# Second cross attention of an eight-core decoder: scores also made with the keys on the partitions, their maxima carried in contraction rows, and GpSimd's weight splits held until the queries are stacked

## The chip, the cores and the metric

One Trainium2 chip, all 8 cores. Each core computes 128 of the 1024 output rows (two batches of 512 rows, four cores for each batch) and repeats for itself what all 512 rows of its batch need. There is no traffic between the cores. The metric is the device time of the slowest core in microseconds. The kernel before takes 759.86 us, the median of 3 runs (752.95 to 760.67).

## The reference, cut to what matters

Six layers follow each other, each added to x: attention, cross attention and a mixture of experts, twice. Float32 everywhere. The change lies in the second cross attention, the fifth layer. Its queries are the 512 rows of x, its keys and values come from 1024 context rows: the first 257 are the image, the other 767 the text. Both parts have a softmax of their own, and the two results are added.

```
q = rms_norm(x @ q_w.T + q_b) * norm_q_w            # 16 heads of 32
k, v         = of ctx[257:], k_w, v_w, norm_k_w     # text
k_img, v_img = of ctx[:257], k_img_w, v_img_w, norm_k_img_w
attention(q, k, v) = softmax(q k.T / sqrt(32)) @ v
x = x + (attention(q, k, v) + attention(q, k_img, v_img)) @ o_w.T + o_b
```

## The kernel before

The program is written engine by engine: one function for each engine and stage (`x1_pe`, `x1_dve`, `x1_act`, `x1_pool`, `x1_sp` are the second cross attention, "X1"), called in order at the program's end. The order of each engine's work is the order of these calls; there is no planner. Engines wait for each other on counted semaphores: `mark` names a point, `when` waits for it, `fills` and `filled` say that a PSUM bank has been written, `frees` and `freed` that it has been read. `open_bank` takes the next bank of a ring and waits until its last content has been read. `keep_warm` puts matmuls of idle rows on TensorE.

Every float32 weight is split into a high part (a copy rounded to fp32r) and a low part (the difference), and a product is three fp32r matmuls for each block of 128 rows (`product`, line 443). The copies and differences of a weight, 128 x 2048 elements each, are lines 418 (copy), 425 (copy on ScalarE) and 432 (difference). `ON_POOL` names the weights that GpSimd splits; in X1 they are X1o (output weight of this layer), F1h0, F1h1, F1h2 and F1d0 (experts of the next layer, "F1"), in this order (`x1_pool`, line 2458). SyncE's queue loads them (line 378).

X1 starts when the layer before has been added to x (line 536). The keys were made long before and lie in a scratch array in memory. For four heads at a time, x1_sp_keys (line 2465) copies them into one of two buffers, `QS` and `KS`, stacked as 96 rows (high, low and high part of 32 dimensions, line 2476), three transfers of 512 KB; the queries are stacked to match in `XT` (high, high, low) by x1_query_rows (line 2362). So one matmul of 96 rows gives the full product. Sixteen heads are four groups m = 0 to 3; group 2 goes to the buffer of group 0 once head 3 has been used, group 3 to that of group 1 after head 7. Behind the transfers of group 2 the queue loads F1h1, behind those of group 3 F1h2.

For each head h, before the change:

- TensorE: scores with the 128 queries on the partitions and the 1024 keys along two banks (line 2297, two matmuls of 512 columns).
- VectorE: the minimum of each part, 767 and 257 columns (line 2400; the queries carry a minus sign, so it is the maximum).
- ScalarE: the exponential with that minimum as bias and a running sum (line 2453), a pair of instructions for each part.
- VectorE: one over the sum (line 2407), and the probabilities times that (line 2410, SBUF to SBUF, 767 and 257 columns).
- TensorE: eight transposes (line 460), so that the keys come to lie on the partitions; ScalarE copies them out (line 2426).
- TensorE, for two heads together: 18 matmuls of the values with the transposed probabilities (line 2321; a float32 matmul is two records in the trace) into one bank for all heads.

After the last head ScalarE and VectorE take the sums out in high and low part (lines 2456 and 2415) and the output product follows (line 443, then line 536). VectorE stacks two of a head's three query parts ahead of the loop for heads 0 and 1, and the parts of heads 2 and 3 after the first minimum (x1_query_lo).

The first attention of the network, "A0", has the form that the change brings to X1: scores in both orientations, the maxima of a pair of heads made negative and split in high and low part (a0_dve_minus, lines 821 and 823), turned by a short matmul (line 741), read out by ScalarE (line 894) and put into rows of the contraction, the exponential without a bias (line 906).

```
for i in range(NH + 2):
    if i + 2 < NH:
        x1_pe_scores(pe, i + 2)
    if i >= 3 and i % 2:
        x1_pe_values(pe, i - 3)
    if i < NH:
        x1_pe_turns(pe, i)
```

Of the kernel before, what the change touches and what calls it, by code (L numbers as in the profile page):

```python
# [22 lines left out]
P = 128  # L23
# [54 lines left out]
COL = dict(gb=0, ub=32, rb=64, img=72, txt=73, half=74, mhalf=75, mone=76, hm=77, iota=81, sel=89, ub1=100)  # L78
# [29 lines left out]
def decoder(nc, a, out, counts):  # L108
    with ExitStack() as ctx:
# [19 lines left out]
        VB = sbuf("VB", [P, 9, 512])  # L129
# [12 lines left out]
        small = sbuf("small", [P, 140])  # L142
# [8 lines left out]
        low = sbuf("low", [P, 2, NH])  # L151
        esum = sbuf("esum", [P, 2, NH])
        einv = sbuf("einv", [P, 2, NH])
# [24 lines left out]
        vflat = VB.rearrange("p a n -> p (a n)")  # L178
# [11 lines left out]
        K2S = [t[0:96, :, :].rearrange("p (i c) n -> p i (c n)", i=4) for t in (QS, KS)]  # L190
        Q2S = XT[0:96, 0, :, 0:S]
# [104 lines left out]
        def raw_place(chunk):  # L296
# [10 lines left out]
            if place >= 2:  # L307
                return place, VB[:, 4 * (place - 2):4 * (place - 1), :], f"F1h{before[-1]}" if before else None
            return place, RAW[:, place], f"F1h{before[-1]}" if before else LAST_HOMES[place]

        def slot_free(chunk):
# [11 lines left out]
            if F1_SLOTS[n] >= SLOTS:  # L323

                return "X1", "s", NH - 1 - 4 * (SLOTS + 1 - F1_SLOTS[n]), 1
# [1543 lines left out]
        def x1_dve_values(v, c):  # L1869
# [4 lines left out]
            dst = VB[:, tile + (kind == "text"), :]  # L1874
            v.wait_ge(*filled(key))
            v.wait_ge(*row_ready(name))
            ins = v.tensor_tensor(dst, bank(key), row(name), ALU.add)
# [251 lines left out]
        def a1_dve(v):  # L2129
# [11 lines left out]
            v.tensor_copy(own_mask[:], MR[:, 2, :]).then_inc(*mark("own_mask", 0))  # L2141
            x1_dve_rows(v, QJOB - 1)

            for i in range(NH + 1):
                if i < NH:
                    v.wait_ge(*filled(("A1", "s", i)))
                    v.tensor_reduce(low[:, 0, i:i + 1], bank(("A1", "s", i)), AX.X, ALU.min).then_inc(*mark("a1_low", i))
# [4 lines left out]
                if i:  # L2152

                    h = i - 1
                    v.wait_ge(*freed(("A1", "s", h)))
                    v.reciprocal(einv[:, 0, h:h + 1], esum[:, 0, h:h + 1]).then_inc(*mark("v_step", ("a1_inv", h)))
                    v.wait_ge(*when("v_step", ("a1_inv", h)))
                    v.tensor_scalar(a1_probs(h), a1_probs(h), einv[:, 0, h:h + 1], None, ALU.mult).then_inc(*mark("a1_probs", h))
# [11 lines left out]
        def a1_act(act):  # L2170
# [9 lines left out]
            for h in range(NH):  # L2180
# [5 lines left out]
                else:  # L2186

                    act.wait_ge(*when("own_mask", 0))
                act.activation(a1_probs(h), bank(key), ACT.Exp, bias=low[:, 0, h:h + 1], scale=-1.0,
                               accum_out=esum[:, 0, h:h + 1]).then_inc(*frees(key))  # L2190
# [86 lines left out]
        PAIR_RING, PT_RING2 = (2, 3, 0, 1), (4, 5, 7)  # L2277
        PARTS = [(0, slice(0, IMG)), (1, slice(IMG, SC))]

        def x1_probs(h):  # L2280
            return PB[:, h % 2 * 2:h % 2 * 2 + 2, :].rearrange("p a n -> p (a n)")
# [5 lines left out]
        def x1_pe_scores(pe, h):  # L2287
# [7 lines left out]
            for j in range(2):  # L2295
                key = ("X1", "s", h, j)
                pe.matmul(open_bank(pe, key, PAIR_RING), Q2S[:, i, m * P:(m + 1) * P],
                          K2S[m % 2][:, i, j * 512:(j + 1) * 512], start=True, stop=True).then_inc(*fills(key))

        def x1_pe_turns(pe, h):  # L2300
            pe.wait_ge(*when("x1_probs", h))
            for j in range(2):
                turn(pe, ("X1", "pT", h, j), x1_probs(h)[:, j * 512:(j + 1) * 512], PT_RING2)

        def x1_turned(h, j):

            return X[:, h % 4 * 2 - 4 + j, :] if h % 4 >= 2 else PB[:, 4 + h % 4 * 2 + j, :]

        def x1_pe_values(pe, first):

            key = ("X1", "acc")
            if first == 0:
                open_bank(pe, key, (6,))
            for h in (first, first + 1):
                for j in range(2):
                    pe.wait_ge(*freed(("X1", "pT", h, j)))
# [520 lines left out]
```

## Time and profile before

| | |
|---|---|
| median of the runs | 759.86 us (752.95 to 760.67) |
| profiled execution, span of the slowest core (core 1) | 755.2 us |
| spans of the eight cores | 745.2 to 755.2 us |
| what lies around the span | not shown by itself; the median is 4.7 us above the span |
| TensorE matmul busy, VectorE, ScalarE, GpSimd | 82%, 70%, 45%, 26% of the span |
| X1, from the sum of the layer before to its own sum (line 536) | 612.1 to 703.3 us, core 1 |
| its loop over the heads, first scores to last values | 633.3 to 698.0 us, core 1 |

The times in the rows count from the first instruction of the core. A line of an engine's timeline is: start, time, engine, line, operation, what is written and read with the shapes, how many in a row, and in brackets how long the engine stood before it and what released it. "PEclk" is the granted TensorE clock, 1.00 being the higher of its two levels.

### The profile page before, as it was taken

The numbers are of one execution on the slowest core, as the hardware profiler recorded it, in microseconds if no ns is written. First come the engines' busy times: TensorE is split into PE (matmuls) and PEld (weight loads), VectorE is DVE, ScalarE is ACT, GpSimd is POOL, SyncE is SP. The second block draws the span as 40 slices with busy tenths as digits, with TensorE's granted clock in tenths as the row PEclk, the third lists the DMA queues.
The fourth block names the chain that finished last, engine by engine and source line by source line (L and its number), as shares of the span: only waits on it lengthen the run. The fifth ranks groups of instructions, "written<-read, shape, count | busy, mean of one in ns | idle before, by whom it ended". The sixth has DMA issues, their size and how long they took to land.

```text
span 755.2 us, 9217 instructions; the slowest of 8 cores (745.2 to 755.2 us)
## 1 busy us (share of the span) xinstructions
PE 621.8 (82%) x3151; PEld 461.5 (61%) x3151; DVE 526.2 (70%) x822; ACT 341.3 (45%) x533; POOL 199.0 (26%) x145
## 2 busy tenths in 40 slices
PE   7977989999998986869998998503846994869998
PEld 3854545678876764658866776402724471657676
DVE  6884357546368684679988999558538559895494
ACT  5022457602233251478767777311214603856482
POOL 5742113303142143000123331061045007170000
PEclk8988789999999998989999999955977997999999
DMA  7478587232041366999999999560294343750742
GB/s 200 128 239 207 141 237 238 61 84 85 1 139 36 107 158 190 264 316 341 327 324 332 331 336 311 177 203 0 87 259 156 80 88 112 176 160 1 279 139 70
DMA packets 53366, 134.45 MB, mean 178 GB/s; under 512 B 7032, under 2 KB 27032, under 8 KB 43720
## 3 DMA queue, kind: packets, MB, share of 16 engines
q1 hardware_dynamic: 46856, 103.71, 46.9%
q0 software_dynamic: 4304, 26.22, 10.5%
q10 hardware_dynamic: 2160, 3.93, 1.4%
q8 instruction: 26, 0.43, 0.2%
q14 instruction: 20, 0.16, 0.1%
HBM read 112.93 MB, written 19.66 MB: 176 GB/s over the span
## 4 chain that ended last, share of the span: by engine, by line
PE 41%; DMA 19%; DVE 15%; issue 12%; ACT 4%; POOL 4%; SPq 4%; POOLq 0%; DVEq 0%; ACTq 0%
PE PSUM L443 26%; DMA RAW<-weights_in 6%; DMA Q<-weights_in,more_i 3%; PE PSUM L460 3%; DMA RAW<-weights_in,more_i 2%; PE PSUM L766 2%; DMA QS<-MR 2%; DVE WR L432 2%; POOL f_rows_in L1394 2%; DMA ROW<-weights_in,more_i 2%; PE PSUM L732 2%; DVE XT L470 1%; PE PSUM L754 1%; DMA f_rows_out<-PB 1%; DVE WR L418 1%
## 5 line engine op out<-in xcount | busy, mean ns | idle before, releaser
L443 PE MATMUL PSUM<-WR,XT 128*128 128x512 f32 (+1 forms) x744 | 179.6, 394 | 10.4 <-DVE XT L470 9.4
L443 PEld LDWEIGHTS PSUM<-WR,XT 128*128 128x128 f32 x744 | 137.3, 193 | 41.7 <-issue 13.7
L432 POOL TENSOR_TENSOR WR<-RAW,WR 128x2048 fp32r<-128x2048 f32 (+1 forms) x21 | 71.5, 3413 | 68.7 <-DVE WR L418 68.3
L443 PE MATMUL PSUM<-WR,SRC 128*128 128x512 f32 x336 | 85.2, 408 | 4.5 <-DVE XT L470 3.6
L460 PE MATMUL PSUM<-ident,PB 128*128 128x128 f32 x300 | 47.9, 296 | 47.3 <-DVE PB L517 29.2
L443 PEld LDWEIGHTS PSUM<-WR,SRC 128*128 128x128 f32 x336 | 64.2, 196 | 19.2 <-issue 6.1
L460 PEld LDWEIGHTS PSUM<-ident,PB 128*128 128x128 f32 x300 | 37.3, 150 | 58.3 <-DVE PB L517 30.6
L465 ACT ACTIVATE XT<-PSUM 128x512 fp32r<-128x512 f32 x49 | 27.7, 597 | 62.4 <-PE PSUM L460 61.5
L815 DVE TENSOR_REDUCE nmx<-PSUM 128x1 f32<-128x384 f32 (+3 forms) x48 | 28.1, 598 | 34.3 <-PE PSUM L733 33.9
L443 PE MATMUL PSUM<-XT,WR 128*128 128x512 f32 x168 | 41.6, 409 | 4.7 <-issue 4.7
L432 DVE TENSOR_TENSOR WR<-RAW,WR 128x2048 fp32r<-128x2048 f32 (+1 forms) x22 | 44.3, 2030 | 0.0
L443 PE MATMUL PSUM<-KS,XT 128*128 128x512 f32 x168 | 41.2, 394 | 2.5 <-DVE XT L470 2.5
L425 ACT ACTIVATE WR<-RAW 128x2048 fp32r<-128x2048 f32 x18 | 34.4, 1911 | 17.5 <-DMA RAW<-weights_in 11.6
L526 POOL TENSOR_TENSOR rs<-rs,small 128x1 f32<-128x1 f32 x19 | 12.9, 681 | 110.1 <-DVE rs L505 95.4
L443 PEld LDWEIGHTS PSUM<-XT,WR 128*128 128x128 f32 x168 | 33.1, 199 | 12.3 <-issue 5.3
L443 PEld LDWEIGHTS PSUM<-KS,XT 128*128 128x128 f32 x168 | 30.9, 188 | 10.2 <-issue 4.0
L470 DVE TENSOR_TENSOR XT<-PSUM,XT 128x512 fp32r<-128x512 f32 x49 | 32.2, 682 | 5.3 <-ACT XT L465 5.0
L906 ACT ACTIVATE PB<-PSUM 128x512 f32<-128x512 f32 (+2 forms) x48 | 24.5, 522 | 24.6 <-PE PSUM L755 24.3
L732 PE MATMUL PSUM<-KS,QS 128*128 128x128 f32 (+3 forms) x64 | 26.3, 462 | 6.2 <-DMA KS<-k_hl 5.4
L256 PE MATMUL PSUM<-idle_rows 128*128 128x512 bf16 x99 | 30.2, 458 | 1.2 <-DVE idle_rows L2618 1.2
L754 PE MATMUL PSUM<-QS,KS 128*128 128x512 f32 (+3 forms) x64 | 25.1, 431 | 5.5 <-DMA QS<-MR 5.5
L397 POOL DMA_INDIRECT Q<-weights_in,more_i x5 | 7.3, 1469 | 82.5 <-DVE WR L432 77.8
(297 smaller groups left out, 1265.1 us busy)
## 6 DMA issues: line engine op xcount, KB each, us to landing
RAW<-weights_in SPq DMA_DIRECT2D x36, 1024.0 KB, 8.3
Q<-weights_in SPq DMA_DIRECT2D x6, 1024.0 KB
CT<-ctxT_in SPq DMA_DIRECT2D x17, 256.0 KB, 4.7
AO<-weights_in SPq DMA_DIRECT2D x4, 1024.0 KB, 9.0
ROW<-weights_in SPq DMA_DIRECT2D x4, 1024.0 KB, 10.2
f_rows_in<-idle_rows SPq DMA_DIRECT2D x2, 1920.0 KB, 11.2
QS<-f_rows_in SPq DMA_DIRECT2D x15, 256.0 KB, 10.6
f_rows_out<-PB ACTq DMA_DIRECT2D x15, 256.0 KB, 8.1
```

The lines of the kernel that those rows point to most:

```text
L256: pe.matmul(PS[b], idle_rows[:, 0:P], idle_rows[:], start=True, stop=True)
L425: act.activation(slot_view(chunk)[:, 0, 0:blocks_of(chunk)], raw_place(chunk)[1], ACT.Copy).then_inc(*split_mark(hi_sem(chunk), chunk, None))
L432: eng.tensor_tensor(dst, raw_place(chunk)[1][:, :, cols], hi, ALU.subtract).then_inc(*split_mark(lo_sem(chunk), chunk, part))
L443: ins = pe.matmul(dst, lhs(l, kb), rhs(r, kb), start=first and kb == 0 and n == 0, stop=last and kb == blocks - 1 and n == 2)
L460: ins = pe.transpose(ps[:, g * P:(g + 1) * P], src[:, g * P:(g + 1) * P], ident[:])
L465: act.activation(dst, grid(bank(key)), ACT.Copy).then_inc(*mark("hi", key))
L470: v.tensor_tensor(dst, grid(bank(key)), hi.bitcast(F32), ALU.subtract).then_inc(*frees(key))
L732: pe.matmul(ps[:, first:first + n], QS[:, slot(x, jj), i * P:n], KS[:, slot(x, jj), 0:n], start=True, stop=False)
L754: pe.matmul(ps[:, cols], KS[:, slot(x, jj), k], QS[:, slot(x, jj), q], start=True, stop=False)
L766: ins = pe.matmul(bank(key)[64 * jj:64 * jj + 64, kt * P:S], V0[:, kt, 2 * x + jj, :], pb_slot(x, n)[:, score_cols(n, jj)], start=kt == 0, ...
L815: v.tensor_reduce(dst, src, AX.X, ALU.max).then_inc(*frees(key))
L906: act.activation(score_rows(n, pb_slot(x, n)), score_rows(n, bank(key)), ACT.Exp, scale=A0_SCALE).then_inc(*frees(key))
```

## The change

Both forms of the scores are now made. The old one (`x1_pe_max`) serves the minima alone; its two banks are free once VectorE has read them. The minima of a pair of heads are negated and split (`x1_dve_minus`), turned by one short matmul (`x1_pe_rows`) and copied by ScalarE into rows 96 to 103 of the stacked queries (`x1_act_rows`); in the stacked keys rows 96 to 103 hold zeros and ones that choose the head and the part (`x1_act_parts`, eight copies at the stage's start, from `key_sel`). The new scores (`x1_pe_scores`) have the keys on the partitions: eight matmuls of 128 columns and 104 rows for each head. Their exponential (`x1_act_exp`) is what the value matmuls read. Each head's values have a column of ones (`V2`, 33 wide), so the sums come with them; the division is done after the sums have been turned back, for four heads at a time (`x1_act_sums`, `x1_pe_back`, `x1_dve_out`), and the finished 128 x 512 result is turned once more for the output product. The transposes of the probabilities, their copies, and the two multiplications by the inverse sum for each head are gone.

VectorE now stacks all its query parts first, and GpSimd waits for them (`query_lo`, 3) ahead of X1o's split. The transfers of group m wait for the new scores of head 4m - 5 instead of the old ones.

```diff
+        MAX_RING, KQ_RING, ROW_RING, SUM_RING, BACK_RING = (0, 1), (2, 3, 4), (5,), (6,), (7,)
+        def x1_pe_rows(pe, p):
+            key = ("X1", "mt", p)
+            pe.wait_ge(*when("x1_ms", p))
+            pe.matmul(open_bank(pe, key, ROW_RING)[96:P, 0:P], MSX[:, p % 2, :].bitcast(F32), ident[:],
+                      start=True, stop=True).then_inc(*fills(key))
+        def x1_pe_scores(pe, h):
+            if h % 2 == 0:
+                pe.wait_ge(*freed(("X1", "mt", h // 2)))
...
+            for c in range(2):
+                ps = open_bank(pe, key, KQ_RING)
+                for n in range(4):
+                    kt = 4 * c + n
+                    ins = pe.matmul(ps[:, n * P:(n + 1) * P], K2S[m % 2][:, i, kt * P:(kt + 1) * P],
+                                    Q2S[:, i, m * P:(m + 1) * P], start=True, stop=True)
...
+            x1_pe_max(pe, 0)
+            x1_pe_max(pe, 1)
+            keep_warm(pe, KQ_RING, 5)
+            x1_pe_rows(pe, 0)
+            x1_pe_max(pe, 2)
+            keep_warm(pe, KQ_RING, 2)
+            early, late = range(0, 5), range(5, len(STEPS1))
+            for p in range(PAIRS + 1):
+                if p < PAIRS:
+                    x1_pe_scores(pe, 2 * p)
+                    if 2 * p + 3 < NH:
+                        x1_pe_max(pe, 2 * p + 3)
+                if p:
+                    x1_pe_values(pe, p - 1, early)
+                if p < PAIRS:
+                    x1_pe_scores(pe, 2 * p + 1)
+                    if 2 * p + 4 < NH:
+                        x1_pe_max(pe, 2 * p + 4)
+                    if p + 1 < PAIRS:
+                        x1_pe_rows(pe, p + 1)
+                if p:
+                    x1_pe_values(pe, p - 1, late)
+                if p >= 3 and p % 2:
+                    x1_pe_back(pe, p // 2 - 1)
+            x1_pe_back(pe, KB - 1)
+            keep_warm(pe, MAX_RING, 5)
+            pe.wait_ge(*when("x1_out", KB - 1))
+            turn(pe, ("X1", "oT"), OUT1, KQ_RING)
...
+        def x1_dve_low(v, h):
+            for part, cols in PARTS:
+                v.tensor_reduce(lowx[:, h, part:part + 1], x1_scores(h)[:, cols], AX.X, ALU.min).then_inc(
+                    *frees(("X1", "s", h, part)))
+        def x1_dve_minus(v, p):
...
+            v.tensor_scalar(parts[:, 0, :], least, -1.0, None, ALU.mult).then_inc(*mark("v_step", ("x1_ms_hi", p)))
+            v.wait_ge(*when("v_step", ("x1_ms_hi", p)))
+            v.scalar_tensor_tensor(out=parts[:, 1, :], in0=least, scalar=-1.0, in1=parts[:, 0, :].bitcast(F32),
+                                   op0=ALU.mult, op1=ALU.subtract).then_inc(*mark("x1_ms", p))
...
         def x1_dve(v):
             ln_stats(v, "X1", OWN)
+            v.tensor_copy(MSX, idle_rows[:, 0:64].rearrange("p (s n) -> p s n", s=2))
+            for tile in range(NC + 1):
...
+                ins = v.tensor_copy(one, cs(name).unsqueeze(1).broadcast_to([P, NH, 1])) if name else v.memset(one, 1.0)
...
+            x1_query_lo(v, 2)
+            x1_query_lo(v, 3)
+            x1_dve_low(v, 0)
+            x1_dve_low(v, 1)
+            x1_dve_minus(v, 0)
+            x1_dve_low(v, 2)
+            for p in range(PAIRS):
+                if p + 1 < PAIRS:
+                    x1_dve_low(v, 2 * p + 3)
+                    x1_dve_minus(v, p + 1)
+                if p >= 4 and p % 2 == 0:
+                    x1_dve_out(v, p // 2 - 2)
+                if 2 * p + 4 < NH:
+                    x1_dve_low(v, 2 * p + 4)
...
         def x1_pool(pool):
+            pool.wait_ge(*when("query_lo", 3))
             for chunk in ("X1o", "F1h0", "F1h1", "F1h2", "F1d0"):
...
-                sp.wait_ge(*filled(("X1", "s", 4 * m - 5, 1)))
+                sp.wait_ge(*filled(("X1", "t", 4 * m - 5, 1)))
```

## Rows read from the trace of the kernel before

**Rows 1.** Timelines of VectorE and GpSimd as the queries are stacked

```profile
626.49 11.61 DVE L2362 CAST XT<-SRC 32x512 fp32r<-32x512 f32 x4
638.13 1.29 DVE L2400 TENSOR_REDUCE low<-PSUM 128x1 f32<-128x257 f32 x2
639.45 0.87 DVE L2362 CAST XT<-SRC 32x512 fp32r<-32x512 f32 x2
...
624.05 2.08 POOL L418 CAST WR<-RAW 128x2048 fp32r<-128x2048 f32 x1 [0.46 <-PE PSUM L443]
626.22 4.50 POOL L432 TENSOR_TENSOR WR<-RAW,WR 128x2048 fp32r<-128x2048 f32 x1
```

**Rows 2.** VectorE's timeline in the loop: multiplications alone, and beside a split

```profile
657.41 0.88 DVE L2410 TENSOR_SCALAR PB<-PB,einv 128x257 f32<-128x257 f32 x2
...
671.52 5.94 DVE L2410 TENSOR_SCALAR PB<-PB,einv 128x257 f32<-128x257 f32 x2
```

**Rows 3.** Timeline of TensorE over one pair of heads

```profile
654.91 0.73 PE L2297 MATMUL PSUM<-KS,XT 96*128 96x512 f32 x2 [0.73 <-ACT PB L2453]
655.57 2.16 PE L2321 MATMUL PSUM<-X,VB 128*32 128x128 f32 x36
657.66 1.09 PE L460 MATMUL PSUM<-ident,PB 128*128 128x128 f32 x8
658.51 0.71 PE L2297 MATMUL PSUM<-QS,XT 96*128 96x512 f32 x2
659.06 1.04 PE L460 MATMUL PSUM<-ident,PB 128*128 128x128 f32 x8
660.83 0.73 PE L2297 MATMUL PSUM<-QS,XT 96*128 96x512 f32 x2 [0.73 <-ACT PB L2453]
```

**Rows 4.** SyncE's timeline, and the landings of its transfers to QS, then to KS

```profile
645.11 1.27 SPq L2476 DMA_DIRECT2D QS<-k_hl  x3
...
DMA to landing us min/median/max: 5.3/7.3/10.1
...
DMA to landing us min/median/max: 5.9/8.2/10.8
```

**Rows 5.** First attention: VectorE's short and wide steps (ns min/median/max), and GpSimd's timeline

```profile
120.08 1.10 DVE L821 TENSOR_SCALAR MS<-nmx 128x8 fp32r<-128x8 f32 x1
...
116.61 4.55 POOL L432 TENSOR_TENSOR WR<-RAW,WR 128x2048 fp32r<-128x2048 f32 x1
...
L608 DVE TENSOR_TENSOR SRC<-PB,SRC x4: 675/1224/1778, 35.4 to 45.3; 128x512 fp32r<-128x512 f32 x4
```

**Rows 6.** Groups by line and shape (count | busy us, mean ns | idle before)

```profile
L823 DVE SCALAR_TENSOR_TENSOR MS<-nmx,MS 128x8 fp32r<-128x8 f32 x8 | 1.3, 169 | 0.3
L1117 DVE TENSOR_TENSOR AO<-PSUM,zden 128x128 f32<-128x128 f32 x16 | 3.5, 283 | 0.1
...
L906 ACT ACTIVATE PB<-PSUM 128x256 f32<-128x256 f32 x8 | 3.1, 384 | 2.6 <-PE PSUM L755 2.5
...
L741 PE MATMUL PSUM<-ident,MS 128*4 128x128 f32 x32 | 5.7, 310 | 1.1 <-DVE MS L823 1.1
```

**Rows 7.** TensorE's timeline after two pauses in the loop

```profile
638.20 1.19 PE L2297 MATMUL PSUM<-QS,XT 96*128 96x512 f32 x2 [3.73 <-issue]
...
677.52 1.97 PE L460 MATMUL PSUM<-ident,PB 128*128 128x128 f32 x8 [4.18 <-DVE PB L2410]
```

**Rows 8.** ScalarE and TensorE at the end of the stage

```profile
698.07 0.60 ACT L2456 ACTIVATE XT<-PSUM 128x512 fp32r<-128x512 f32 x1 [2.53 <-PE PSUM L2321]
...
699.52 3.02 PE L443 MATMUL PSUM<-WR,XT 128*128 128x512 f32 x12
```

**Rows 9.** ScalarE's first work of the stage

```profile
616.61 0.60 ACT L465 ACTIVATE XT<-PSUM 128x512 fp32r<-128x512 f32 x1 [12.34 <-PE PSUM L460]
```

**Rows 10.** TensorE's timeline in the first attention: a short product and its successor

```profile
89.64 0.33 PE L732 MATMUL PSUM<-KS,QS 128*128 128x128 f32 x1
89.80 0.23 PE L733 MATMUL PSUM<-mask_qk,identb 128*128 128x128 bf16 x1
```

More of the change, by code:

```diff
@@ L307, in raw_place @@
             if place >= 2:
-                return place, VB[:, 4 * (place - 2):4 * (place - 1), :], f"F1h{before[-1]}" if before else None
+                return place, VB[:, 2048 * (place - 2):2048 * (place - 1)].rearrange("p (k n) -> p k n", k=KB), f"F1h{before[-1]}" if before else None
             return place, RAW[:, place], f"F1h{before[-1]}" if before else LAST_HOMES[place]
@@ L2274, in a1_sp @@
                 load_chunk(sp, chunk)
[L2277 to L2281, printed above, removed]
+        MAX_RING, KQ_RING, ROW_RING, SUM_RING, BACK_RING = (0, 1), (2, 3, 4), (5,), (6,), (7,)
+        PARTS = [(1, slice(IMG, SC)), (0, slice(0, IMG))]
+        PAIRS = NH // 2
+        STEPS1 = [(kt, kt, 0) for kt in range(SPLIT + 1)] + [(kt, kt + 1, 1) for kt in range(SPLIT, NC)]
         def x1_scores(h):
@@ L2296, in x1_pe_scores @@
                 key = ("X1", "s", h, j)
[L2297 to L2314, printed above, removed]
[L2315 to L2324 removed]
+                pe.matmul(open_bank(pe, key, MAX_RING), Q2S[0:96, i, m * P:(m + 1) * P],
+                          K2S[m % 2][0:96, i, j * 512:(j + 1) * 512], start=True, stop=True).then_inc(*fills(key))
@@ new lines, in x1_pe_values @@
+        def x1_pe_values(pe, p, steps):
+            m, half = divmod(p, 2)
+            key = ("X1", "acc", m)
+            if 0 in steps:
+                if half == 0:
+                    open_bank(pe, key, SUM_RING)
+                if p == 0:
+                    pe.wait_ge(*when("x1_ones", 0))
+                for h in (2 * p, 2 * p + 1):
+                    for c in range(2):
+                        pe.wait_ge(*freed(("X1", "t", h, c)))
+            for n in steps:
+                kt, tile, part = STEPS1[n]
+                cols = slice(256 * half + P * part, 256 * half + P * part + P)
+                for j in range(2):
+                    ins = pe.matmul(bank(key)[64 * j:64 * j + 33, cols], V2[:, tile, 2 * p + j, :],
+                                    x1_probs(2 * p + j)[:, kt * P:(kt + 1) * P],
+                                    start=n in (0, SPLIT + 1), stop=n in (SPLIT, len(STEPS1) - 1))
+            if len(STEPS1) - 1 in steps:
+                ins.then_inc(*mark("x1_pv", p))
@@ L2326, in x1_pe, with x1_pe_back @@
+        def x1_pe_back(pe, m):
+            key = ("X1", "back", m)
+            pe.wait_ge(*freed(("X1", "acc", m)))
+            ps = open_bank(pe, key, BACK_RING)
+            for n in range(4):
+                ins = pe.transpose(ps[:, n * P:n * P + 97], SUMS[0:97, n * P:(n + 1) * P], ident[0:97, 0:97])
+            ins.then_inc(*fills(key))
         def x1_pe(pe):
@@ L2428, in x1_act @@
         def x1_act(act):
+            x1_act_parts(act)
             ln_hi(act, "X1", OWN, "A1")
```

193 lines of the change are left out of this document (105 added, 88 removed).

## The prediction

> **What bounds the kernel now.** I read the timelines of all engines in X1, then the groups, the transfers, and the first attention, which already has the new form. TensorE is the busiest engine on the page (82%), but not here. One pair of heads takes 5.92 us from score to score [rows 3], while the steps themselves, by the distances of their starts, are two heads' scores (2 x 0.55), sixteen transposes (2 x 0.85) and the values (2.09), 4.9 us; the rest is waiting for ScalarE and VectorE. Two other losses are larger. VectorE's first four copies of the query stack take 11.61 us, two undisturbed ones 0.87 [rows 1]: the first waits for GpSimd's subtraction to end and the others for what follows it. The same happens to the multiplications in the loop, 5.94 us in place of 0.88 [rows 2]. So a short VectorE step with both ends in SBUF waits for a whole GpSimd instruction, of 2.08 or 4.50 us; the minima, which read PSUM, do not.
>
> **What a pair costs afterwards.** Prices by starts, at full clock. A transpose is 0.85 / 8 = 0.106 us [rows 3]; a new score product is also a load of 128 columns and 128 moving ones, so I take 0.106. No short product of this size follows another in the trace. The bounds are 0.106 and the 0.16 from a short product to the matmul behind it in the first attention [rows 10]; the transpose is nearer, since nothing else lies in between. A head: 0.85. Values: the same 36 records, 2.09 (33 columns loaded for 32). Minimum scores: 2 x 0.55. The turn of the minima: its 0.31 is mostly latency [rows 6]; two records, 0.15. The turn back, every second pair, 0.44. So TensorE needs 1.7 + 1.1 + 2.09 + 0.15 = 5.05 us, 5.5 with a turn back. ScalarE: four exponentials of 512 columns at 0.60 or less (the same shape in [rows 8]), the rows 0.38 [rows 6], half of the sums 0.3: 3.1. VectorE: 2 x 1.29 [rows 1], two negations at 0.17 [rows 6], half the output steps, 0.5: 3.4. Both are covered by TensorE. Removed for good: the multiplications, 14 us with their holds, the transposes and their copies. TensorE would save 0.9 us for each pair if nothing else were late.
>
> The Trainium skill (TensorE: Matmul & The Clock Gate, Back-to-back issue gap) gives about 81 ns for a sustained matmul of 128 columns with its weight load. By it the ten heads on the path would save 80 x 0.025 = 2.0 us and the time would be 763.9; the transposes here, 106 ns, speak against it.
>
> **What is late next: the keys.** Group m's keys may only be fetched when head 4m - 5 has been used. In the trace the first issue is at 645.11 and the third 0.85 later; if the longest of the three landings, 10.1 us, is the last one's, the keys are there 11.0 us after the release; for KS, spaced alike, 10.8 makes it 11.7 [rows 4]. Today four heads take 11.8 us and more, and the keys just make it. Afterwards the order of TensorE puts the minimum scores of head 8 behind the new scores of head 3 by 0.55 + 0.15 + 0.95 + 0.85 + 0.55 + 1.15 + 0.85 = 5.05 us. TensorE is strictly in order, so it stands 5.9 us there, and again at head 12. After such a pause it runs at half the clock: two score matmuls take 1.19 instead of 0.73, eight transposes 1.97 instead of 1.04, the latter after 4.18 us of idling [rows 7]. I charge 1.8 us for a return from such a pause: the 0.93 of those transposes and as much again on the steps behind them, an estimate. The second pause comes out at 3.7 us, nearest to that 4.18, so I charge it too.
>
> **Where GpSimd goes.** It starts X1o when the stack is done: copy 2.17 to the next start, subtraction 4.4 [rows 1], then F1h0 the same. The stack is free of it: 6 x 0.435 = 2.6 us. But the negations read and write SBUF, and the one in the first attention that met a GpSimd subtraction took 1.10 instead of 0.17, ending at 121.18 as GpSimd ended at 121.16 [rows 5]. A wide subtraction with two SBUF inputs is held as well, 675 to 1778 ns [rows 5]. So the first negation meets X1o's subtraction and the second F1h0's copy. Queued behind them on VectorE is the next minimum, on TensorE the turn, the third head's minimum scores and all new scores.
>
> **The schedule on core 1.**
> - Stage start: a copy and nine columns of ones ahead of the layer norm. Small steps, about 0.1 each: +1.0 us (0.6 to 1.7). The stack runs 627.5 to 630.1.
> - The eight key-part copies on ScalarE: four of 514 elements, four of 1534, by 0.38 for 256 and 0.60 for 512 columns 7.9 us in all; ScalarE has been idle 12.34 us before 616.61 [rows 9]: nothing. If that cover went, 7.9.
> - Minimum of head 0 to 631.4; head 1's scores come only then (two banks), its minimum ends at 633.6.
> - GpSimd: copy from 630.2, subtraction 632.4 to 636.9, copy to 638.9. Negations end at 639.1 instead of 634.0.
> - Turn, head 2's minimum scores at low clock, its minimum to 641.9; head 3's to 645.1; the negations of pair 1 and the rows: heads 2's scores at 646.6 (unheld 640.0).
> - Head 3's new scores, 3.5 later: 650.1. Keys of group 2: 661.1.
> - 0.55 + 0.15 + 0.95 + 1.8, then 3.45 to the end of head 7's scores: 668.0. Keys of group 3, 11.0 later: 679.0 (11.7 for the other bound). A hold of pair 4's negation by F1h1's split, about 2 us, is hidden in that wait.
> - 1.65 + 1.8, then 5.5 for pair 5: 688.0. Head 11's end (686.1) lets GpSimd start F1h2 in QS, 6.5 us, then F1d0. Pair 7's negations fall into it: +2.6. Pair 6 5.0 less the missing 0.55, pair 7 4.25, last values 2.1: 701.4.
> - Tail: today 1.5, from the end of the last values (698.0, where ScalarE takes them) to 699.52 [rows 8]. Afterwards sums 0.65, turn back 0.6, inverse and three small steps 1.0 (their size in [rows 6]), turn 0.6, high 0.6, low 0.7: 4.3. Output product at 705.7 against 699.52: +6.2.
> - Next layer: F1h4 and F1h5 are asked for at the last values, 2.7 us earlier relative to its start: -0.2. GpSimd is done at 697.6, no wait.
>
> **Sum.** +6.0 us on a profiled execution whose span is 755.2: 761.2. The page gives only the span; the median is 4.7 above it, and I keep that: 759.86 + 6.0 = 765.9 us. What a measurement of this kernel can tell from no change is about 1%, 7.6 us. The forecast is "no change, on the slow side".
>
> **Rivals.**
> - *The negations pass.* They are four elements wide; seven of eight in the first attention took 0.17, but these had no GpSimd beside them [rows 5, 6]. Then the start gains 6.6 and the end 2.6: 756.7. Chance 0.2.
> - *The keys land sooner*, 8 us after the release, as the second of the three did: 3 us less twice and less lost clock, 7.8: 758.1. For it, the queue is emptier; against, F1h1 follows as today. Alone 0.1; with the first rival 749, 0.05.
> - *Slower: the short products cost 0.16.* It decides where TensorE is the bound, ten heads between the pauses and after them, 10 x 8 x 0.054 = 4.3: 770.2. For it [rows 10]; against, the transposes. It decides from 0.13 on. Chance 0.2.
> - The forecast itself: 0.45, its own range 762 to 769.
>
> Slower by over 1% (above 767.5): 0.35 of the forecast's share and 0.8 of the slow rival, 0.33. Faster by over 1% (below 752.3): nearly all of the double case, a fifth of the first rival, a little of the second and of what I have not seen: 0.14. Within: 0.53. Range 752 to 772: it leaves out most of the double case and the slow rival's far end.
>
> **What would show it.** Stack copies of 0.44 each, GpSimd's first copy right behind. A negation of several us with its end at GpSimd's; otherwise the first rival. TensorE idle some 6 us ahead of head 8's and some 4 ahead of head 12's minimum scores, released by the transfers, and doubled durations behind them. Starts of the short products 0.106 apart. A tail of 4.3 us. If TensorE never stood for the keys, the stage would end near 692 and I would be wrong by 14 us.

## The result, and the profile after

The changed kernel takes 773.43 us in the median (768.93 to 776.46, four runs), the kernel before 760.26 in the same job (752.95 to 765.64). The ratio is 1.0192, with an interval of 1.0144 to 1.0240: 1.9% slower. The prediction was 765.9 us with a range of 752 to 772, so it was on the right side of "no change" and too low, and its range does not hold the time. Every ratio below is to the kernel before in the same job, whose median was 756 to 760 us, and leaves out executions that fell into a slower state, as those of any kernel sometimes do; the medians count them all.

The head of the page of the changed kernel, slowest core (core 5): span, then busy time of each engine, its share and its instructions, and the granted clock in 40 slices.

```profile
span 767.2 us, 9204 instructions; the slowest of 8 cores (751.9 to 767.2 us)
PE 638.9 (83%) x3178; PEld 474.6 (62%) x3178; DVE 507.1 (66%) x817; ACT 335.0 (44%) x489; POOL 195.5 (25%) x145
PEclk7998889999999998999999998757868995778999
```

The other stages are as they were. The next layer, from X1's sum to the next one's, takes 47.9 to 49.7 us on a core in both kernels (50.5 on one core of the kernel before), and the loss lies in X1. I measure the stage from the start of VectorE's sum of the layer before to the start of X1's own (on core 5 612.12 and 714.48, 102.4 us). The low-clock time beside it is length x (1 - granted clock) x 2, since the lower level is half of the upper one.

| kernel | ratio to before (95%) | stage, mean of 8 cores (range) | of it at 1.2 GHz, mean (range) |
|---|---|---|---|
| before | 1 | 90.4 us (89.3 to 91.9) | 18.8 us (16 to 24) |
| changed | 1.0192 (1.0144 to 1.0240) | 104.0 (98.5 to 108.7) | 44.3 (24 to 59) |

The stage grew by 13.6 us, and the median by 13.2. The prediction had 6.2 us of that. The missing 7.4 go for the most part with TensorE's clock, as the schedule and the experiments below show.

Core 5 lends itself to the comparison with the predicted schedule, because its stage starts at 612.12 and that of the schedule (core 1 of the kernel before) at 612.1. VectorE's and GpSimd's timelines while the queries are stacked and the first maxima negated (start, us, engine, line, operation, shapes, how many, idle before and its releaser):

```profile
626.88 2.63 DVE L2413 CAST XT<-SRC 32x512 fp32r<-32x512 f32 x6
...
633.76 2.30 DVE L2438 TENSOR_SCALAR MS<-nmx 128x4 fp32r<-128x4 f32 x1 [0.20 <-DVE nmx L2426]
636.10 1.79 DVE L2440 SCALAR_TENSOR_TENSOR MS<-nmx,MS 128x4 fp32r<-128x4 f32 x1
...
644.77 0.17 DVE L2438 TENSOR_SCALAR MS<-nmx 128x4 fp32r<-128x4 f32 x1 [0.20 <-DVE nmx L2426]
...
629.57 1.89 POOL L422 CAST WR<-RAW 128x2048 fp32r<-128x2048 f32 x1 [5.58 <-DVE XT L2413]
631.54 4.50 POOL L436 TENSOR_TENSOR WR<-RAW,WR 128x2048 fp32r<-128x2048 f32 x1
635.99 1.89 POOL L422 CAST WR<-RAW 128x2048 fp32r<-128x2048 f32 x1
```

The stack takes 2.63 us where four of its six casts took 11.61 [rows 1]. GpSimd starts 0.03 us behind its last cast. The first negation, four elements wide, then ends at 636.06 with GpSimd's subtraction (636.04), and the second at 637.89 with GpSimd's copy (637.88); undisturbed each takes 0.17.

TensorE's timeline on the same core, with the end of the stack's hold, the pauses for keys and the tail:

```profile
637.95 0.64 PE L2313 MATMUL PSUM<-ident,MS 128*32 128x128 f32 x2 [3.62 <-DVE MS L2440]
...
646.94 1.97 PE L2328 MATMUL PSUM<-XT,QS 104*128 104x128 f32 x8 [0.47 <-ACT XT L2511]
...
652.08 1.97 PE L2328 MATMUL PSUM<-XT,QS 104*128 104x128 f32 x8
...
658.89 1.29 PE L2348 MATMUL PSUM<-PB,VB 128*33 128x128 f32 x20
660.11 1.11 PE L2328 MATMUL PSUM<-XT,KS 104*128 104x128 f32 x8
663.61 0.85 PE L2306 MATMUL PSUM<-QS,XT 96*128 96x512 f32 x2 [2.39 <-DMA QS<-k_hl]
...
669.89 1.11 PE L2328 MATMUL PSUM<-XT,KS 104*128 104x128 f32 x8
670.84 0.68 PE L2306 MATMUL PSUM<-QS,XT 96*128 96x512 f32 x2
...
680.57 0.76 PE L2306 MATMUL PSUM<-KS,XT 96*128 96x512 f32 x2 [2.33 <-DMA KS<-k_hl]
...
683.68 1.97 PE L2328 MATMUL PSUM<-XT,QS 104*128 104x128 f32 x8
...
694.71 1.12 PE L2328 MATMUL PSUM<-XT,KS 104*128 104x128 f32 x8
...
711.43 3.01 PE L447 MATMUL PSUM<-WR,XT 128*128 128x512 f32 x12
```

The group of eight short products takes 1.97 us at 646.94, 652.08 and 683.68, and 1.11 at 660.11, 669.89 and 694.71. Pair 5, from 683.68 to 694.71, lasts 11.0 us where I had put 5.5. The windows of this core show why (window, its length, busy time of PE, PEld, DVE, ACT and POOL with counts, granted clock, DMA share, GB/s):

```profile
640.00:645.00 5.00, 5.00 (x21) 4.62 (x20) 2.61 (x6) 1.79 (x3) 2.47 (x1) 0.50 0.00 0
645.00:650.00 5.00, 4.53 (x16) 2.77 (x17) 1.46 (x4) 2.17 (x4) 0.00 (x0) 0.50 0.02 5
650.00:655.00 5.00, 5.00 (x31) 3.77 (x28) 1.60 (x4) 0.60 (x1) 0.00 (x0) 0.50 0.00 0
...
685.00:690.00 5.00, 5.00 (x32) 3.77 (x31) 1.62 (x4) 1.05 (x3) 0.00 (x0) 0.50 0.00 0
```

In each of the windows from 640 to 655 the granted clock is 0.50, that is 1.2 GHz (it is so from 630 on), though TensorE stands for only half a microsecond in them. I had charged 1.8 us for a return from a pause.

The queue's two issues, at the end of head 3's and of head 7's new scores (654.05 and 671.00):

```profile
654.08 1.27 SPq L2590 DMA_DIRECT2D QS<-k_hl  x3
...
671.03 1.25 SPq L2590 DMA_DIRECT2D KS<-k_hl  x3
```

From issue to use it is 9.53 and 9.54 us.

At the end of the stage core 5 is an exception. GpSimd's F1h2 and F1d0 meet the last pair's negation, and on the seven other cores TensorE stands 1.72 us for it, here on core 0:

```profile
692.70 0.41 PE L2313 MATMUL PSUM<-ident,MS 128*32 128x128 f32 x2 [1.72 <-DVE MS L2440]
```

On core 5 this negation takes 0.51 us and TensorE does not stand.

### The profile page after: what moved, and what is told of

It reads as the page before. It is cut to its first block, busy times and chain, and to the rows that moved or that the text cites. A ratio compares the mean times of both kernels' runs of the same rounds, so it can differ in the third digit from the quotient of the medians.

```text
span 767.2 us, 9204 instructions; the slowest of 8 cores (751.9 to 767.2 us)
## 1 busy us (share of the span) xinstructions
PE 638.9 (83%) x3178; PEld 474.6 (62%) x3178; DVE 507.1 (66%) x817; ACT 335.0 (44%) x489; POOL 195.5 (25%) x145
## 4 chain that ended last, share of the span: by engine, by line
PE 40%; DVE 19%; DMA 17%; issue 11%; POOL 5%; ACT 4%; SPq 3%; POOLq 0%; DVEq 0%; ACTq 0%
PE PSUM L447 22%; DMA RAW<-weights_in 5%; DVE WR L436 3%; PE PSUM L464 2%; PE PSUM L770 2%; DMA RAW<-weights_in,more_i 2%; DMA QS<-MR 2%; DVE XT L474 2%; PE PSUM L2328 2%; PE PSUM L736 2%; POOL f_rows_in L1398 2%; DMA KS<-k_hl 2%; DVE KS L436 1%; DMA ROW<-weights_in,more_i 1%; PE PSUM L758 1%
## 5 line engine op out<-in xcount | busy, mean ns | idle before, releaser
L464 PE MATMUL PSUM<-ident,PB 128*128 128x128 f32 x172 | 30.0, 304 | 40.4 <-DVE PB L521 28.4
L464 PEld LDWEIGHTS PSUM<-ident,PB 128*128 128x128 f32 x172 | 22.8, 155 | 47.5 <-DVE PB L521 29.9
L2426 DVE TENSOR_REDUCE nmx<-PSUM 128x1 f32<-128x767 f32 (+1 forms) x32 | 20.6, 685 | 37.1 <-PE PSUM L2306 37.1
L910 ACT ACTIVATE PB<-PSUM 128x512 f32<-128x512 f32 (+2 forms) x48 | 24.5, 521 | 25.2 <-PE PSUM L759 24.9
L2519 ACT ACTIVATE PB<-PSUM 128x512 f32<-128x512 f32 x32 | 18.5, 596 | 25.5 <-PE PSUM L2328 25.3
```

Of the source, the lines that this page charges most:

```text
L464: ins = pe.transpose(ps[:, g * P:(g + 1) * P], src[:, g * P:(g + 1) * P], ident[:])
L910: act.activation(score_rows(n, pb_slot(x, n)), score_rows(n, bank(key)), ACT.Exp, scale=A0_SCALE).then_inc(*frees(key))
L2426: v.tensor_reduce(lowx[:, h, part:part + 1], x1_scores(h)[:, cols], AX.X, ALU.min).then_inc(*frees(("X1", "s", h, part)))
L2519: act.activation(x1_probs(h)[:, c * 512:(c + 1) * 512], bank(key), ACT.Exp, scale=-1.0).then_inc(*frees(key))
```

## The experiments

**Theory.** The new form is cheaper for TensorE, but three things eat that up: GpSimd's instructions hold VectorE's negations, TensorE stands for the keys of heads 8 and 12, and behind each stand it works at 1.2 GHz for much longer than I charged. **Rivals**: the wait itself costs, and not what it collides with; the short products themselves are too dear; the clock has nothing to do with the stands.

### GpSimd's wait alone, and the change without it

`e1_wait_only` is the kernel before with one line more:

```diff
             x1_pool_norm(pool, QJOB)
+            pool.wait_ge(*when("query_lo", 3))
             for chunk in ("X1o",
```

> The kernel before with one part of the change: GpSimd waits for the four stacked queries ahead of X1o's split; the loop is the old one. All theories: the stack takes some 3.5 us instead of 13.4, the first minimum starts about 9 us earlier. Theory 'port' (a short SBUF-to-SBUF step of VectorE waits for a whole GpSimd instruction): the 13.3 us of X1o and F1h0 then lie on the multiplications of heads 0 to 3, two holds of 4 to 6 us each, and only 0 to 4 us are left of the 9: 756 to 760. Rival 'the stack alone was held': 9 us gained, 751.

Measured: 0.9992 (0.9948 to 1.0036), stage 91.6 us in the mean. VectorE and GpSimd on core 0:

```profile
615.31 1.73 DVE L2362 CAST XT<-SRC 32x512 fp32r<-32x512 f32 x4
...
620.97 5.39 DVE L2410 TENSOR_SCALAR PB<-PB,einv 128x257 f32<-128x257 f32 x2
...
627.66 5.45 DVE L2410 TENSOR_SCALAR PB<-PB,einv 128x257 f32<-128x257 f32 x2
...
621.45 4.49 POOL L432 TENSOR_TENSOR WR<-RAW,WR 128x2048 fp32r<-128x2048 f32 x1
```

Four casts take 1.73 us in place of 11.61 [rows 1], and the multiplications behind them 5.39 and 5.45 in place of 0.88 [rows 2]. The wait moves the hold from one VectorE step to the next and gains nothing here.

`e2_no_wait` is the changed kernel without that line.

> The changed kernel without GpSimd's wait: the whole stack of six copies meets X1o's and F1h0's splits again. Theory 'port': the stack takes 12 to 14 us instead of 2.6, but GpSimd is done with both weights by then, so the first negation is not held (0.17 instead of 2.3 and 1.8 us). 9 to 11 us lost and 4 to 5 regained: 4 to 7 us above the changed kernel, 777 to 780. If the holds of the negations were not a matter of GpSimd, they stay as they are, and the loss is the full 9 to 11: 783.

Measured: 1.0308 (1.0168 to 1.0449), stage 108.8 us. Its six casts take 12.50 us on core 5 and its first negations 0.17 and 0.16. So in the new form the wait takes 4.8 us off the stage, since a chain of six casts is held longer than two negations. The interval of this ratio overlaps with that of the changed kernel.

### The negation

`e4_act_minus` makes the negation on ScalarE, in one multiplication by -1 and without the low part (the rounded maximum then stands in every exponential of a query and in their sum alike):

```diff
-            v.tensor_scalar(parts[:, 0, :], least, -1.0, None, ALU.mult)
-            v.scalar_tensor_tensor(out=parts[:, 1, :], in0=least, scalar=-1.0, in1=parts[:, 0, :].bitcast(F32),
-                                   op0=ALU.mult, op1=ALU.subtract)
+            act.activation(parts[:, 0, :], least, ACT.Copy, scale=-1.0)
```

> The changed kernel with the negations on ScalarE, one instruction for a pair, and no low part of the maxima (the softmax does not depend on it). VectorE has no SBUF-to-SBUF step left in the loop. Theory 'port': no step waits for GpSimd; the first turn comes 4.5 to 5 us earlier, the last pair's turn 1 to 2 us earlier; the transfers of group 2 are released 5 us earlier, and all moves by that: 5 to 8 us less than the changed kernel, 765 to 768. Rival 'the start is covered by a slow clock or the keys': within 2 us.

Measured: 1.0098 (1.0050 to 1.0147), stage 95.0 us, 9.0 less than in the changed kernel. The rest of the loss stays, and so do the stands for keys: 3.3 and 2.9 us in the mean of the cores, 2.8 and 2.6 in the changed kernel. The longest, TensorE's waits on core 7 (line waited for, us in total, times, longest):

```profile
PE PSUM L2306 <- DMA KS<-k_hl: 4.8, 1, 4.8
PE PSUM L2306 <- DMA QS<-k_hl: 4.7, 1, 4.7
```

Core 7 had 3.70 and 4.07 in the changed kernel. On core 5, which has 51.3 us at low clock here, they are only 0.92 and 0.56: a slow TensorE comes late itself and fills the wait with work.

`e9_no_low` leaves the negation on VectorE and drops only its second instruction.

> The changed kernel with the negation still on VectorE, but in one instruction: the second one, which makes the low part, is left out (the subtracted maximum then is the rounded one, the same for every key of a query). Theory: each of the two instructions ends only with GpSimd's low split beside it, so a pair's negation behind a split costs 2 to 4 us in two instructions and about 2 in one; five of the eight pairs are so held, of which two matter before the first turn and one at the last pair: 2 to 5 us of time, and some of the low clock with it, 766 to 771 us where the changed kernel has 773. Rival: the one that is left takes the whole hold (it starts at the same time and ends with the same split), then no gain over 1 us.

Measured: 1.0123 (1.0034 to 1.0212), stage 101.0 us, 3.0 less than in the changed kernel; 769.82 us. The interval overlaps with that of the changed kernel, so it is the trace that decides. VectorE and GpSimd on core 7:

```profile
634.46 2.79 DVE L2438 TENSOR_SCALAR MS<-nmx 128x4 fp32r<-128x4 f32 x1 [0.20 <-DVE nmx L2426]
...
632.72 4.50 POOL L436 TENSOR_TENSOR WR<-RAW,WR 128x2048 fp32r<-128x2048 f32 x1
```

The one instruction ends at 637.25, GpSimd's subtraction at 637.22. The second one no longer waits for GpSimd's next copy: negations end 9.2 us behind the stack's start, and 11.0 in the changed kernel. What a hold costs is the remainder of the GpSimd instruction that each VectorE step meets, not a fixed price.

The Trainium skill (SBUF — State Buffer, SBUF: two separate sides) calls the ports that VectorE and GpSimd share an exclusive lock that is held for the whole instruction. The ends here, 0.02 and 0.01 us apart in the changed kernel and 0.03 in this one, agree.

### The keys

`e6_half_keys` is the changed kernel with each group of keys fetched in two halves, each as soon as its own buffer half is free:

```diff
-                sp.wait_ge(*filled(("X1", "t", 4 * m - 5, 1)))
+                for half in range(2):
+                    sp.wait_ge(*filled(("X1", "t", 4 * m - 7 + 2 * half, 1)))
...
```

Each half is three transfers of the keys of two heads.

> The changed kernel, only the transfers of the keys of heads 8 to 15 are changed: each group goes in two halves of three transfers, the first for two heads issued when the second head of the group two earlier has its scores, the second when the fourth has. Nothing is left out. Theory: the two pauses of TensorE ahead of heads 8 and 12 (2.4 and 2.3 us where the clock was low, 4.7 and 4.8 us at full clock) go, and with them the clock that is lost behind them; since in the changed kernel the clock is lost at the first turns already, the gain is 5 to 9 us: 764 to 769 us. Rival, that the pauses for keys hide nothing but time in which TensorE would wait for VectorE's negations anyway: under 2 us. Rival, that the pauses are where the clock is lost: the stage at under 95 us on every core, 758 us or less.

Measured: 1.0065 (1.0016 to 1.0113), 761.85 us, stage 96.8 (93.8 to 101.4): 1.3 points less than the changed kernel, or 9.6 us where 5 to 9 were expected; the stage is 7.2 us shorter. The stages are not all under 95, so the clock is not lost at these stands alone. Core 5, SyncE, then TensorE, then VectorE:

```profile
631.63 9.65 SPq L2594 DMA_DIRECT2D QS<-k_hl  x6
...
651.18 0.68 PE L2308 MATMUL PSUM<-QS,XT 96*128 96x512 f32 x2
655.25 0.41 PE L2315 MATMUL PSUM<-ident,MS 128*32 128x128 f32 x2 [3.39 <-DVE MS L2442]
...
650.67 4.32 DVE L2440 TENSOR_SCALAR MS<-nmx 128x4 fp32r<-128x4 f32 x1 [0.19 <-DVE nmx L2428]
```

The first keys are asked for at 631.63, and head 8's products no longer wait (651.18). But right behind them it stands 3.39 us for pair 4's negation, held by GpSimd's F1h1. In the changed kernel TensorE stood 1.19 us for that hold on core 5, from 671.5, while the keys of group 3 were on their way; the wait for these covered it, as the prediction had said.

`e8_act_keys` has both edits, the negation on ScalarE and the keys in halves.

> As the kernel with all three edits, without the added idle-row products. Theory: the clock is lost in a pause of some microseconds ahead of it, here the 2.3 us between the two first products for the minima and the 1.0 us ahead of the first turn; it falls in about 10 to 15 us of the stage and costs half of that, 3 to 7 us: 748 to 756 us. Rival, that those two pauses are too short to matter: the same time as with the idle rows.

Measured: 0.9856 (0.9807 to 0.9905), 747.09 us, 1.4% faster than the kernel before, stage 83.7 us (78.6 to 89.5), 17.9 at low clock in the profiled execution, one of the longer ones (751.31 us). The negation alone had taken off 0.9 points and the keys alone 1.3; together it is 3.4. In the stage it is 9.0 and 7.2 us alone and 20.4 together. Each wait was the cover of the other.

### The clock

`e3_warm` is the changed kernel with idle-row products in TensorE's pauses, 9 between the first two minimum products, 22 instead of 5 before the first turn, 16 and 12 ahead of the keys of heads 8 and 12, and 8 before the last turn:

```diff
             x1_pe_max(pe, 0)
+            keep_warm(pe, KQ_RING, 9)
             x1_pe_max(pe, 1)
-            keep_warm(pe, KQ_RING, 5)
+            keep_warm(pe, KQ_RING, 22)
```

> The changed kernel with idle-row matmuls in TensorE's pauses: 9 between the first two minimum scores, 22 instead of 5 ahead of the first turn, 16 ahead of head 8's and 12 ahead of head 12's minimum scores, 8 ahead of the last pair's turn. Nothing else changes. Theory 'clock' (the low clock that outlasts the pauses is what the forecast missed): granted clock 1.00 through most of the loop, pairs of 5.6 us everywhere, 6 to 10 us less than the changed kernel: 763 to 767. Rival 'transfers and holds bound it anyway': within 2 us of the changed kernel, as time won by a faster clock turns into longer waits for the keys.

Measured: 1.0155 (1.0043 to 1.0268), 763.6 us, stage 97.0 with 12.2 us at low clock in place of 44.3. The hold and the waits for keys are still there, the latter now filled in part with idle rows; 7.0 us of stage is what less low clock gives back, close to the 7.4 that the prediction missed. This rests on the stages of one execution's eight cores: the ratio is only 0.4 points below that of the changed kernel, with intervals that overlap widely.

`e5_act_warm` has the negation on ScalarE and idle rows. Its expectation speaks of 10 products before the first turn; the kernel that ran had 5 there, as before.

> The changed kernel with two edits together: the negation of the maxima on ScalarE, in one multiplication by -1 without the low part, and idle-row products of TensorE in its pauses (9 between the two first products for the minima, 10 instead of 5 before the first turn, 14 ahead of head 8's keys, 12 ahead of head 12's). Theory: two causes add up, GpSimd's hold on VectorE's negations (about 5 us) and TensorE's low clock after its pauses (24 to 59 us of low clock in the stage in the changed kernel, 16 to 24 in the kernel before). With the hold gone the stage took 90.2 to 101 us at 20 to 51 us of low clock, with the idle rows 92.1 to 99.8 us at 4 to 18 us; together the stage should take 86 to 91 us with under 12 us at low clock, and the kernel 748 to 755 us, 3 to 8 us under the kernel before of this job. Rival: the two are the same microseconds (the hold makes the pause that costs the clock), then it is no faster than the better of the two alone, some 761 us.

Measured: 1.0015 (0.9961 to 1.0070), 758.35 us, stage 90.7, 14.1 us at low clock. The stage is shorter than in either part alone (95.0 and 97.0), and the waits for keys remain. The time is above the 748 to 755 us that I expected.

`e7_act_keys_warm` adds the halved keys and leaves the idle rows at 9 between the first two products. It too ran with 5 products before the first turn, not the 10 of its expectation.

> All three edits: negation on ScalarE (no low part), keys in halves issued earlier, and 9 + 10 idle-row products at the first pauses of TensorE only. Theory: no pause is left from the first scores to the last pair, TensorE keeps its full clock; the stage is TensorE's work at full clock, 8 pairs of 5.5 us and the stack and tail around them, 82 to 87 us, and the kernel 742 to 750 us, 8 to 14 us under the kernel before. Rival: TensorE's clock falls in this mix of short products though it does not pause; then the stage stays over 90 us and the kernel over 754.

Measured: 747.45 us in the median of 743.08, 747.05, 747.85 and 779.02, beside 756.18 of the kernel before, too few for an interval. Stage 80.8 (78.1 to 82.9), 8.9 us at low clock. The stages are on the whole shorter than expected, and the clock still fell on every core for 3 to 13 us.

Two cores of one execution of `e8_act_keys` show what the clock does. The windows of core 3, then those of core 5:

```profile
616.00:621.00 5.00, 3.39 (x8) 1.23 (x9) 2.72 (x5) 0.85 (x3) 4.71 (x2) 0.61 0.23 94
621.00:626.00 5.00, 5.00 (x17) 3.54 (x18) 1.29 (x2) 1.57 (x3) 4.92 (x3) 0.50 0.01 2
...
646.00:651.00 5.00, 5.00 (x29) 3.44 (x28) 1.29 (x2) 1.74 (x4) 4.92 (x2) 0.50 0.56 127
651.00:656.00 5.00, 5.00 (x50) 3.87 (x51) 1.81 (x3) 2.57 (x6) 1.38 (x1) 0.97 0.17 36
...
619.00:624.00 5.00, 3.03 (x8) 1.02 (x9) 3.05 (x6) 1.22 (x3) 4.35 (x2) 0.74 0.26 105
624.00:629.00 5.00, 4.17 (x24) 3.03 (x24) 2.57 (x4) 1.46 (x3) 4.92 (x3) 0.92 0.00 2
629.00:634.00 5.00, 4.42 (x28) 2.99 (x30) 2.52 (x4) 2.75 (x6) 3.51 (x1) 0.76 0.66 161
634.00:639.00 5.00, 5.00 (x47) 3.80 (x44) 1.35 (x3) 2.26 (x5) 0.00 (x0) 0.90 0.41 104
```

The same instructions in the same order, and the same pause of 2.3 us ahead of the second minimum product. Core 5 has its clock back after the idle rows, loses it once more and has it back in the window from 634 to 639: 6.3 us at low clock, stage 78.6. Core 3 works at 1.2 GHz until 651, 34 us of the stage, which takes 89.5. A window in which TensorE is busy throughout has 29 records on core 3 (646 to 651) and 47 on core 5 (634 to 639).

`e10_full_fill` fills every pause up to the second pair, on top of the two edits:

```diff
             x1_pe_max(pe, 0)
+            keep_warm(pe, KQ_RING, 9)
             x1_pe_max(pe, 1)
-            keep_warm(pe, KQ_RING, 5)
+            keep_warm(pe, KQ_RING, 10)
             x1_pe_rows(pe, 0)
             x1_pe_max(pe, 2)
-            keep_warm(pe, KQ_RING, 2)
+            keep_warm(pe, KQ_RING, 4)
```

Inside the first pair there are 3 more behind the first head's new scores, 3 behind the second's and 2 behind the turn.

> Negation on ScalarE without low part, keys of heads 8 to 15 in halves issued earlier, and idle-row products in all of TensorE's pauses up to the second pair: 9 between the two first products for the minima, 10 instead of 5 before the first turn, 4 instead of 2 behind it, and 3, 3 and 2 inside the first pair. Theory: the cores that stand at 84 to 89 us of stage without filling (34 us at low clock with TensorE busy all the time) and those at 78.6 (6 us) differ in nothing but the clock, which falls in the pauses of 1 to 2.3 us around the first turn; with these filled every core stays at full clock: stage 76.5 to 80 us on all cores, low clock under 5 us, the kernel 740 to 746 us. Rival: the clock falls where TensorE is busy as well, whatever was before; then the stages still spread over 78 to 89 us and the kernel stays at 747.

Measured: 0.9788 (0.9704 to 0.9873), 743.14 us, the lowest ratio of all, though its interval overlaps with that of `e8_act_keys`. The stage takes 77.2 to 77.5 us on all eight cores and none of them loses the clock at all. Core 2, the windows after the first products, then ScalarE's negation and GpSimd's subtraction:

```profile
630.00:635.00 5.00, 4.67 (x22) 2.19 (x22) 2.16 (x4) 0.58 (x2) 4.92 (x2) 1.00 0.01 2
635.00:640.00 5.00, 4.90 (x30) 3.17 (x29) 2.47 (x5) 2.07 (x5) 4.92 (x3) 1.00 0.17 52
640.00:645.00 5.00, 5.00 (x47) 3.74 (x48) 2.37 (x5) 2.66 (x7) 1.90 (x1) 1.00 0.51 109
...
632.88 0.21 ACT L2446 ACTIVATE MS<-nmx 128x4 fp32r<-128x4 f32 x1 [3.49 <-DVE nmx L2432]
...
630.92 4.52 POOL L436 TENSOR_TENSOR WR<-RAW,WR 128x2048 fp32r<-128x2048 f32 x1
```

That speaks clearly against the rival that the clock falls whatever was before: idle rows are all that this kernel has beyond `e8_act_keys`, and with them the stage is 6.4 us shorter and the spread over the cores is gone. The last two rows show why ScalarE is the place for the negation: 0.21 us in the middle of GpSimd's subtraction, where VectorE's took 2.30.

The Trainium skill (TensorE: Matmul & The Clock Gate, HAM oscillation — how this bites in real kernels) describes a matmul kernel that waits for transfers between its groups of products and loses the full clock over and over. The runs with and without filled pauses agree with that; how long core 3 then stayed low while busy is this case's own number.

`e11_fill_no_wait` is that kernel without GpSimd's wait.

> As the kernel with all pauses filled, without GpSimd's wait for the stacked queries, so that the splits start beside VectorE's casts of the query stack as in the kernel before. Theory: the casts are held again, two GpSimd splits of 4.5 us beside them, and the scores start 5 to 6 us later, while nothing of what follows on VectorE is held by much, the negations being ScalarE's: 4 to 7 us slower than with the wait. Rival: the wait only moves the hold from the casts to the minima and values of VectorE behind them: within 2 us.

Measured: 0.9944 (0.9906 to 0.9983), 754.65 us, stage 88.9, so 11.6 us longer than with the wait. VectorE and GpSimd on core 2:

```profile
624.37 12.51 DVE L2419 CAST XT<-SRC 32x512 fp32r<-32x512 f32 x6
...
624.10 4.50 POOL L436 TENSOR_TENSOR WR<-RAW,WR 128x2048 fp32r<-128x2048 f32 x1
628.54 2.08 POOL L422 CAST WR<-RAW 128x2048 fp32r<-128x2048 f32 x1
630.70 4.56 POOL L436 TENSOR_TENSOR WR<-RAW,WR 128x2048 fp32r<-128x2048 f32 x1
```

Six casts take 12.51 us, in place of 2.6. I had expected 4 to 7: I counted 5 to 6 us for the casts, but they stand behind three GpSimd instructions in a row, the first subtraction, the next copy and the next subtraction, and end 9.9 us later. And with TensorE's longer pause 12.3 us of low clock come back.

## Why the prediction was wrong

The predicted schedule beside core 5, both from a stage start at 612.1:

| point | predicted | measured |
|---|---|---|
| the stack | 627.5 to 630.1 | 626.88 to 629.51 |
| negations of pair 0 end | 639.1 | 637.89 |
| head 2's new scores start | 646.6 | 646.94 |
| head 3's end, keys asked for | 650.1 | 654.05 |
| head 8's minimum products | 661.1 | 663.61 |
| head 7's scores end | 668.0 | 671.00 |
| head 12's minimum products | 679.0 | 680.57 |
| head 11's scores end | 686.1 | 690.79 |
| output product | 705.7 | 711.43 |

- **The step that failed is the clock term**, "I charge 1.8 us for a return from such a pause". Its mechanism is right and its size is not. I compare core 5 with the same steps at 2.4 GHz, by the distances of their starts (given below under "the short products"). Behind head 8's keys, 663.61 to 671.00, the low clock costs 1.7 us, as charged. Between head 2's scores and head 3's end, 7.1 us in place of 3.5, it costs 3.4, and there I had charged nothing: the schedule has low clock only for head 2's minimum products. Behind head 12's keys, 680.57 to 694.71, 14.1 us where the steps need 8.0 at full clock, it costs 6.2 and not 1.8. That is 7.8 us more than charged. The keys give back 2.9 and the last pair's hold 2.6; steps that are dearer at full clock too, and small differences, add 3.4. So core 5 comes to its output product 5.7 us late. Core 5 is not the worst: cores 1 and 6, with 58.7 us at low clock, have stages of 108.7.
- I took the 1.8 us from one group of eight transposes behind one pause [rows 7], 0.93 us, and doubled it. The same timeline (kernel before, core 1) says what that return cost in all:

```profile
680.28 3.34 PE L2321 MATMUL PSUM<-PB,VB 128*32 128x128 f32 x36
683.54 1.10 PE L460 MATMUL PSUM<-ident,PB 128*128 128x128 f32 x8
```

From 677.52 to 683.54 are 6.0 us for transposes, scores and values that take 0.85 + 0.55 + 2.09 = 3.5 at full clock [rows 3], so 2.5 us. The kernel before has 16 to 24 us at low clock in this stage; that the changed one would have 24 to 59 does not follow from it.

- **The held negations: right at the start, too dear at the end.** Predicted end 639.1, measured 637.89. The rival "the negations pass" is out. With the negation off VectorE the stage was 9.0 us shorter, where this rival was priced at 6.6 at the start and 2.6 at the end; but part of the 9.0 is clock (29.8 us low in the mean in place of 44.3), and 3.0 of it came with the second instruction alone. The hold at the end was charged with 2.6 us: on core 5 it did not come, and on the other seven cores TensorE stood 1.72 us for it.
- **The keys: right in kind, a little too dear.** 11.0 us from release to use were predicted, 9.53 and 9.54 measured, since the longest landing was 8.7 us and not 10.1 [rows 4]. TensorE's stands were 2.39 and 2.33 us in place of 5.9 and 3.7 (1.9 to 4.1 over all cores); the low clock filled part of the wait. Without them the stage of the kernel without held negations was 11.3 us shorter (95.0 to 83.7).
- **The short products: a second, smaller miss.** 0.95 us for eight (669.89 to 670.84), 0.119 each, between my 0.106 and the 0.13 from which the slow rival was to decide. The Trainium skill's 81 ns for a matmul of 128 columns with its load (TensorE: Matmul & The Clock Gate, Back-to-back issue gap) is not reached here. A pair is 0.95 + 0.95 for the scores, 0.61 + 0.61 for the minimum products, 1.22 + 1.00 for the values and 0.33 for the turn, 5.7 us and not 5.05 at full clock. A turn back adds 0.34. Most of the turn's price I had called latency; in a full queue it still takes its 0.33.
- **Small terms**: the multiplications that went take 24.9 us on core 1 of the kernel before, holds included, and not 14, which is their time without holds; the sum does not use it. The columns of ones cost less than 1.0 us (the stack starts 0.6 us sooner than predicted); the tail from the last values (706.96) to the output product takes 4.5 us, predicted 4.3; the next layer is unchanged.
- **The sum** went by one core and one schedule. The growth of the stage is 13.6 us in the mean, predicted 6.2. The 4.7 us between span and median can hardly be work around the span: here the profiled execution takes 768.93 us with a span of 767.2. They cancel in the difference.

What is shown and what is not: that GpSimd's hold, the wait for keys and the lost clock carry the loss is shown, as taking the three away turns +1.9% into -2.1%. With all three gone the stage takes 77.3 us, 13.1 less than before the change. Their shares depend on the order in which they are taken away (negation, keys, idle rows: 9.0, 11.3 and 6.4 us). What the idle rows give is seen in the stages of one execution of each kernel; in no pair of kernels with and without them are the intervals of the ratios apart. Open is what makes one core stay at 1.2 GHz for 30 us while it is busy, where another comes back after a few with the same instructions.

## What to carry to other kernels

When a change makes TensorE the bound and puts single waits between its groups, price the low clock from whole stretches of the trace at either level, not from the first group behind a pause, and fill the short pauses at the start of the stage first. Put small steps between SBUF tensors on ScalarE where GpSimd works beside VectorE. Take away two waits that lie over each other together: alone they took off 0.9 and 1.3 points, jointly 3.4.

## What the hardware did that I had not expected

- In `e8_act_keys` TensorE stayed at 1.2 GHz from about 618 to 651 us on core 3, although from 621 on it was busy in all of each 5-us window but one (4.53 us there); eight short products took 1.97 us there, 1.11 at 2.4 GHz.
- With the pauses filled, all eight cores agreed within 0.3 us in a stage in which they had spread over 10 us.
- A VectorE instruction of four elements per partition took 4.32 us beside GpSimd's subtraction, and the same step on ScalarE 0.21.
- Six casts of 0.44 us (2.63 together) took 12.5 with two weight splits beside them: a chain of short steps is held by each GpSimd instruction in turn, not once.
